# Two LayerNorms normalised on GpSimd, a last bias added by TensorE, and new orders on five engines

## The chip, the cores and the metric

The kernel runs on one Trainium2 chip, on all 8 of its cores. Each core takes four of the 32 batches, with 128 tokens of 256 channels each, and shares nothing with the others. The metric is the device time of the slowest core in microseconds. In this text PE is TensorE (matrix products; PEld is its weight loads), DVE is VectorE, ACT is ScalarE, POOL is GpSimd and SP is SyncE, which issues the DMAs.

## The reference

A stream `x` of 32 x 128 x 256 goes through four blocks. Each reads a LayerNorm of the stream and adds its output, times the tanh of a gate, to the stream. `ctx` is a second input of the same shape.

```python
x = x + tanh(g_xattn[0]) * retention(layernorm(x), ctx, ctx, Wq, Wk, Wv)     # a: no softmax, rotary, decay mask
x = x + tanh(g_ffn[0])   * experts(layernorm(x), Wg, bg, We, be)             # b: 8 experts, best 2 per token
x = x + tanh(g_xattn[1]) * attention(ctx, layernorm(x), ctx, ...)            # c: 16 heads, softmax
x = x + tanh(g_ffn[1])   * mixed_attention(layernorm(x), ...)                # d, e: per batch, 2 of 4 sets of Wq, Wk, Wv

def layernorm(x):        return (x - mean(x)) / sqrt(var(x) + 1e-5)
def mixed_attention(h):  # weights of the batch from its mean token
    w = top_two_softmax(relu(mean(h) @ Wg1 + bg1) @ Wg2 + bg2)
    q, k, v = (h @ sum(w[e] * W[e]) + sum(w[e] * b[e]) for W, b in (q, k, v))
    return softmax(q k' / 4) v @ Wo + bo
```

## The kernel before

Everything of a core stays in its SBUF. All inputs are packed in one array `data`, which twenty DMAs of SP fill by parts: the stream (`x0` to `x2`), the transposed context (`ctxt0` to `ctxt2`), the weights, and `masks`, a part with the identity, the decay mask, the gates and small biases. All arithmetic is in fp32; an expert product is made of three passes over halves of the numbers (`we_h`, `we_l`, `b_th`, `b_tl`).

The work is cut into steps named `stage_step.batch`. For each engine a string of the table `SCHEDULE` lists its steps, and the engine issues them strictly in this order; an instruction that must wait holds all behind it. What a step waits for is written in the step itself, as semaphores (`after(...)`). `BANK` gives each product of TensorE one of eight PSUM banks, and a product waits until the former user of its bank has been read.

The steps that matter here:
- The norm of a stage `k` (a, b, c or d): `k_st`, `k_ag` on VectorE (statistics to mean and variance, tile `k_mv`); `k_ve`, `k_rs` on GpSimd (variance plus epsilon, power -0.5, tile `k_rstd`); `k_sh` on VectorE (minus mean times that, `k_nmr`); `k_nm` on ScalarE (multiply and add over 128x256, tile `k_xn`, L419); `k_tr` on TensorE (transposes, L781), copied to SBUF by ScalarE.
- Stage a: `a_q`, `a_k`, `a_v`, `a_r` (scores), `a_o`. VectorE and GpSimd turn queries and keys.
- Stage b: `b_g` (gate logits), `b_g0` to `b_w4` on VectorE with the exponential `b_e` on ScalarE (L361), giving `b_wt`; `b_w` on TensorE transposes it (L897); `b_be` is the bias of the experts, `b_m0` to `b_m3` are the expert products, two experts each, added by VectorE in the steps `b_m0a` to `b_m3b` (L671).
- Stages c and e, the two attentions: `q` and `k` products, `s` (scores, L808), `m0` to `m3` (row maxima on VectorE, L678), `mt` (their transpose), `u` (scores less the maximum, L817 and L820), `p0` to `p3` (exponentials on ScalarE, L369), `v` (L830), `z0` to `z3` (transposes and reciprocal on VectorE, tiles `ty`, `rz`, `zy`, `yt`), `o` (output product) and a residual on VectorE. `c_k` products and their copies `c_km` (L383) need only the context.
- Stage d: `d_tr`, `d_h`, `d_lg` (logits), the top two and their shares on VectorE, `d_c0a` to `d_c2a` on ScalarE and `d_c0b` to `d_c2b` on VectorE (mixing of weights, tile `d_wx`, L490 and L769), then `d_q`, `d_k`, `d_v`.
- `e_yb` on ScalarE adds the mixed bias of the values to `e_yt` (L466), and `e_o` multiplies by `Wo`.
- `warm` and `idle` are products of a tile of zeros, which nobody reads. An `idle` step is two of them, a pair. The order holds 18 pairs: four before the first transposes, one behind them, five in stages c and d, eight near the end.

`c_xb`, `d_xb` on GpSimd prepare residuals, and `c_vp` copies the values of stage c from the context. The part `masks` is loaded first.

Of the kernel before, what the change touches and what calls it, by code (L numbers as in the profile page):

```python
# [8 lines left out]
ALU = mybir.AluOpType  # L9
# [52 lines left out]
        c_tr.2 idle.5 c_s.1 c_q.2 c_v.0 c_s.2 idle.6 c_mt.1 c_tr.3 c_u.1 c_o.0 c_q.3 c_mt.2 c_v.1 c_s.3 c_u.2 d_tr.0 c_o.1 d_h.0
        d_lg.0 c_v.2 c_mt.3 idle.7 idle.8 idle.9 d_tr.1 c_u.3 c_o.2 d_h.1 d_q.0 d_lg.1 d_k.0 c_v.3 d_v.0 e_s.0 d_tr.2 c_o.3
        d_h.2 d_k.1 d_lg.2 d_q.1 d_v.1 e_s.1 e_mt.0 d_tr.3 e_u.0 d_h.3 d_k.2 d_v.2 d_lg.3 d_q.2 e_v.0 e_mt.1 e_s.2 e_u.1 e_o.0
        d_k.3 d_q.3 e_v.1 e_mt.2 e_s.3 e_u.2 d_v.3 idle.10 idle.11 e_mt.3 e_v.2 e_u.3 e_o.1 idle.12 idle.13 e_v.3 e_o.2 idle.14
# [8 lines left out]
        d_k.0 d_nm.2 d_v.0 d_i.1 d_c1a.1 d_tr.2 d_c2a.1 d_c0a.1 d_k.1 d_q.1 d_i.2 d_e.2 d_v.1 d_nm.3 e_mt.0 d_c1a.2 d_tr.3
        d_c2a.2 d_c0a.2 e_p0.0 e_p1.0 e_p2.0 e_p3.0 d_k.2 d_e.3 d_q.2 d_v.2 e_mt.1 d_i.3 d_c1a.3 e_yb.0 d_c0a.3 e_p0.1 e_p1.1
        e_p2.1 e_p3.1 d_k.3 d_q.3 d_c2a.3 e_mt.2 e_p0.2 e_p1.2 e_p2.2 e_p3.2 e_yb.1 e_mt.3 d_v.3 e_p0.3 e_p1.3 e_p2.3 e_p3.3
        e_yb.2 e_yb.3
# [997 lines left out]
```

## Time and profile before

| | |
|---|---|
| median of 3 runs | 131.44 us (131.42 to 131.54) |
| the profiled execution | 132.72 us; slowest core 130.0 us, fastest 128.4 us |
| TensorE, page of the profile | 120.3 us busy, 93% of the span, 1312 instructions |
| VectorE | 99.0 us, 76% |
| ScalarE | 73.2 us, 56% |
| GpSimd | 35.3 us, 27% |
| loads and stores | 10.14 MB in DMAs of SP, the loads up to about 36 us |

```profile
PE   5999999999899999999899989999799989989980
```

This row is the busy share of TensorE in tenths in 40 slices of the span. The span runs from the first to the last instruction of the slowest core; the execution's time has 2.7 us around it. An engine that is busy is not always useful: zero matmuls count as busy. A timeline row gives start, length, engine, line, operation, output and inputs, number of instructions merged, and in brackets the idle time before it and what ended it. A chain row gives the same without the operation.

### The profile page before, as it was taken

The numbers are of one execution on the slowest core, as the hardware profiler recorded it, in microseconds if no ns is written. First come the engines' busy times: TensorE is split into PE (matmuls) and PEld (weight loads), VectorE is DVE, ScalarE is ACT, GpSimd is POOL, SyncE is SP. The second block draws the span as 40 slices with busy tenths as digits, with TensorE's granted clock in tenths as the row PEclk, the third lists the DMA queues.
The fourth block names the chain that finished last, engine by engine and source line by source line (L and its number), as shares of the span: only waits on it lengthen the run. The fifth ranks groups of instructions, "written<-read, shape, count | busy, mean of one in ns | idle before, by whom it ended". The sixth has DMA issues, their size and how long they took to land.

```text
span 129.8 us, 3747 instructions; the slowest of 8 cores (128.4 to 130.0 us)
## 1 busy us (share of the span) xinstructions
PE 120.3 (93%) x1312; PEld 101.0 (78%) x1312; DVE 99.0 (76%) x314; ACT 73.2 (56%) x186; POOL 35.3 (27%) x79
## 2 busy tenths in 40 slices
PE   5999999999899999999899989999799989989980
PEld 2699999988788788788669768896768878778770
DVE  1323898957699999988998697969989799885341
ACT  0832626999622053333646474998689979584520
POOL 6223768693420406020220806020110002000200
PEclk9999999999999999999999999999999999999999
DMA  4899999998600000000000000000000001000111
GB/s 103 144 233 290 288 326 325 349 360 303 253 8 0 0 0 0 3 5 0 0 5 0 5 0 0 8 0 0 8 0 0 5 3 42 4 0 5 40 40 40
DMA packets 3473, 10.36 MB, mean 80 GB/s; under 512 B 384, under 2 KB 1536, under 8 KB 3328
## 3 DMA queue, kind: packets, MB, share of 16 engines
q1 hardware_dynamic: 3456, 10.14, 25.4%
q8 instruction: 10, 0.16, 0.6%
q14 instruction: 7, 0.06, 0.2%
HBM read 9.62 MB, written 0.52 MB: 78 GB/s over the span
## 4 chain that ended last, share of the span: by engine, by line
PE 68%; ACT 12%; DVE 10%; issue 7%; DVEq 1%; ACTq 0%
PE bank L776 48%; PE bank L830 6%; PE bank L808 5%; PE bank L817 5%; ACT c_km L383 4%; ACT data L369 3%; DVE e_smx L678 3%; PE bank L781 2%; ACT we_h L354 1%; PE bank L820 1%; ACT e_km L383 1%; DVE e_zy L711 1%; DVE e_yt L718 1%; ACT b_xn L419 1%; DVE e_ty L699 1%
## 5 line engine op out<-in xcount | busy, mean ns | idle before, releaser
L369 ACT ACTIVATE data<-bank 128x512 f32<-128x512 f32 x32 | 16.7, 604 | 7.5 <-PE bank L820 7.5
L671 DVE SCALAR_TENSOR_TENSOR data<-bank,b_wt,data 128x256 f32<-128x256 f32 x32 | 15.4, 480 | 1.1
L776 PE MATMUL bank<-idle 128*128 128x128 f32 (+1 forms) x76 | 14.2, 341 | 1.4 <-DVE idle L613 1.4
L776 PEld LDWEIGHTS bank<-idle 128*128 128x128 f32 x76 | 11.5, 222 | 4.0 <-issue 2.4
L287 POOL TENSOR_TENSOR e_xb<-data,gbo 128x256 f32<-128x256 f32 x4 | 2.9, 726 | 33.8 <-DVE e_out L517 25.6
L776 PE MATMUL bank<-data 128*128 128x128 f32 (+1 forms) x80 | 11.9, 296 | 0.0
L776 PE MATMUL bank<-we_h,b_th 128*128 128x512 f32 x32 | 11.3, 434 | 0.0
L678 DVE TENSOR_REDUCE e_smx<-bank 128x4 f32<-128x512 f32 x16 | 10.4, 678 | 0.7 <-PE bank L808 0.5
L776 PEld LDWEIGHTS bank<-data 128*128 128x128 f32 x80 | 10.5, 191 | 0.4
L678 DVE TENSOR_REDUCE c_smx<-bank 128x4 f32<-128x512 f32 x16 | 10.2, 673 | 0.1
L776 PE MATMUL bank<-we_l,b_th 128*128 128x512 f32 x32 | 10.1, 396 | 0.0
L776 PE MATMUL bank<-we_h,b_tl 128*128 128x512 f32 x32 | 10.0, 395 | 0.0
L776 PE MATMUL bank<-d_t,d_wx 128*128 128x128 f32 x64 | 8.8, 284 | 0.7 <-DVE d_wx L769 0.7
L769 DVE SCALAR_TENSOR_TENSOR d_wx<-data,d_r,d_wx 128x512 f32<-128x512 f32 x12 | 8.8, 747 | 0.3 <-ACT d_wx L490 0.2
L490 ACT ACTIVATE d_wx<-data,d_r 128x512 f32 x12 | 8.3, 722 | 0.9 <-DVE d_r L576 0.7
L776 PEld LDWEIGHTS bank<-d_t,d_wx 128*128 128x128 f32 x64 | 7.7, 191 | 1.1 <-issue 0.8
L776 PEld LDWEIGHTS bank<-we_l,b_th 128*128 128x128 f32 x32 | 6.0, 189 | 1.4
L776 PEld LDWEIGHTS bank<-we_h,b_tl 128*128 128x128 f32 x32 | 6.0, 188 | 1.5
L419 ACT ACTIVATE c_xn<-data,c_nmr,c_rstd 128x256 f32<-128x256 f32 x4 | 2.4, 602 | 8.1 <-DVE c_nmr L537 8.1
L383 ACT ACTIVATE e_km<-bank,d_bx,data 128x128 f32<-128x128 f32 x16 | 6.1, 473 | 1.3 <-PE bank L776 1.3
L817 PE MATMUL bank<-e_qt,e_km 32*128 32x128 f32 x128 | 5.9, 294 | 0.4 <-DVE e_smx L678 0.4
L817 PEld LDWEIGHTS bank<-c_qt,c_km 32*128 32x128 f32 x128 | 5.2, 186 | 1.2 <-issue 1.2
(164 smaller groups left out, 291.0 us busy)
## 6 DMA issues: line engine op xcount, KB each, us to landing
data<-packed SPq DMA_DIRECT2D x1, 3456.0 KB, 23.1
data<-packed SPq DMA_DIRECT2D x6, 512.0 KB, 12.6
data<-packed SPq DMA_DIRECT2D x7, 256.0 KB, 7.9
data<-packed SPq DMA_DIRECT2D x4, 128.0 KB, 5.4
out<-e_out SPq DMA_DIRECT2D x4, 128.0 KB, 2.0
data<-packed SPq DMA_DIRECT2D x1, 384.0 KB, 9.1
data<-packed SPq DMA_DIRECT2D x1, 176.5 KB, 2.5
```

The source lines that it names most:

```text
L287: return nc.gpsimd.tensor_tensor(dst, a, b, ALU.add)
L369: nc.scalar.activation(pt[s][g][:, :, :], tiles(psum(f"{s}_u{g}", t)), ACT.Exp).then_inc(sem[f"{s}_u.free"], 1)
L383: last = nc.scalar.activation(km[s][t % len(km[s])][:, m, odd], psum(step, t)[:, m * P:(m + 1) * P], ACT.Identity, bias=bk[:, odd, m:m + 1 ...
L419: nc.scalar.activation(xn[:, :], stream[t], ACT.Identity, bias=nmr[k][now][:, 0:1], scale=rstd[k][now][:, 1:2]).then_inc(sem[f"{k}_xn_done ...
L490: nc.scalar.activation(d_wx[:, j], c["wx"][:, bass.ds(chosen[t][0] * (3 * KT * D) + j * KT * D, KT * D)], ACT.Copy, scale=top["d"]["r"][no ...
L671: nc.vector.scalar_tensor_tensor(stream[t], psum(s[:4], t)[:, i * D:(i + 1) * D], b_wt[now][:, e:e + 1], stream[t], ALU.mult, ALU.add).the ...
L678: nc.vector.tensor_reduce(mx[k][now][:, GH * g:GH * (g + 1)], tiles(psum(f"{k}_s{g}", t)), axis=AX.X, op=ALU.max, negate=True).then_inc(se ...
L769: nc.vector.scalar_tensor_tensor(d_wx[:, j], w, share, d_wx[:, j], ALU.mult, ALU.add).then_inc(sem[f"d_c{j}"], 1)
L776: return nc.tensor.matmul(dst, lhs, rhs, start=k == 0, stop=k == last)
L808: ins = nc.tensor.matmul(psum(f"{s}_s{g}", t)[:, m * D:(m + 1) * D], qt[s][t % TWO][rows(g), m], km[s][t % len(km[s])][rows(g), m].rearran ...
L817: nc.tensor.matmul(psum(f"{s}_u{g}", t)[:, j * P:(j + 1) * P], km[s][t % len(km[s])][rows(g), j // 2, j % 2], qt[s][t % TWO][rows(g), j // ...
L830: ins = nc.tensor.matmul(out_of[rows(g), j // 2, :, j % 2], vp[s][t % TWO][:, h], pt[s][g][:, j].rearrange("p (q a) -> p q a", a=BLK), sta ...
```

## The change

**The norms of stages c and d.** The steps `c_sh`, `d_sh` (VectorE) and `c_nm`, `d_nm` (ScalarE) are gone. GpSimd gets `c_nm` and `d_nm`, one operation that subtracts the mean and multiplies by the power, with one value per partition for each. The norms of a and b stay as they are.

**The last bias.** For batch 3 the bias step `e_yb` is gone. A product `f_b` of the bias column, repeated over 128 columns, with `Wo` starts the bank, and `f_o` adds the product of `e_yt` and `Wo` to it.

**The orders.** All five strings of `SCHEDULE` and the table `BANK` are new. There are ten zero pairs instead of 18: five before the first transposes, two in stages c and d, three near the end. The first loads of SP were `masks x0 ctxt0 x1 wq0 wk0 x2 ctxt1 wv0 turn`, now they are `x0 wv0 x1 masks ctxt0 ctxt1 wk0 x2 wq0 turn`; `ctx` is the last.

```diff
 SCHEDULE = {
     "pe": """
-        warm.0 idle.0 idle.1 idle.2 idle.3 a_tr.0 idle.4 a_q.0 a_tr.1 a_k.0 a_q.1 a_k.1 a_v.0 a_v.1 a_tr.2 a_k.2 a_q.2 a_tr.3
+        warm.0 idle.0 idle.1 idle.2 idle.3 idle.4 a_tr.0 a_v.0 a_v.1 a_tr.1 a_k.0 a_k.1 a_q.0 a_q.1 a_tr.2 a_k.2 a_k.3 a_r.0
...
     "sp": """
-        in_masks.0 in_x0.0 in_ctxt0.0 in_x1.0 in_wq0.0 in_wk0.0 in_x2.0 in_ctxt1.0 in_wv0.0 in_turn.0 in_ctxt2.0 in_rows.0
+        in_x0.0 in_wv0.0 in_x1.0 in_masks.0 in_ctxt0.0 in_ctxt1.0 in_wk0.0 in_x2.0 in_wq0.0 in_turn.0 in_ctxt2.0 in_we0.0
...
+INTO = {"f_o": "f_b"}
...
 def products(step):
+    if step in INTO:
+        return []
...
 def bank_of(product, t):
+    if product == "e_o" and t == NB - 1:
+        product = "f_b"
...
 def released(product, t):
+    if product == "f_b":
+        return "e_o.free", NB
...
+                if s[2:] == "nm":
+                    k = s[0]
+                    xn = {"c": c_xn, "d": d_xn}[k]
+                    after(pool, f"{k}_rstd_done", t + 1)
+                    after(pool, f"{k}_tr.full", t)
+                    nc.gpsimd.tensor_scalar(xn[:, :], stream[t], mv[k][now][:, 0:1], rstd[k][now][:, 1:2], ALU.subtract,
+                                            ALU.mult).then_inc(sem[f"{k}_xn_done"], 1)
...
-                if s[2:] == "nm":
+                if s[2:] == "nm" and s[0] in "ab":
                     k = s[0]
-                    xn = {"a": a_xn, "b": b_xn, "c": c_xn, "d": d_xn}[k]
+                    xn = {"a": a_xn, "b": b_xn}[k]
...
+                if s == "f_b":
+                    after(pe, "d_bx", 2 * (t + 1))
+                    after(pe, "e_v.full", NB)
+                    for k in range(KT):
+                        ins = nc.tensor.matmul(psum(s, t)[:, 0:D], d_bx[t][:, 3 * KT + k:3 * KT + k + 1].broadcast_to([P, P]), wo[:, k],
+                                               start=k == 0, stop=False)
+                if s == "f_o":
+                    after(pe, "e_y_done", NB)
+                    for k in range(KT):
+                        ins = nc.tensor.matmul(psum("f_b", t)[:, 0:D], yt["e"][now][:, k], wo[:, k], start=False, stop=k == KT - 1)
+                    ins.then_inc(sem["e_o.full"], 1)
```

**Three places in the order.** The first is TensorE ahead of the transpose of the first gate weights (the row with input `b_wt`). The rows with `we_h` and `we_l` are expert products, three rows each. Before:

```order
L781 MATMUL bank<-data,b_xn 128x128 x2
L776 MATMUL bank<-a_qt,a_kt 128x128 x2
L776 MATMUL bank<-we_h,b_th 128x512 x2
L776 MATMUL bank<-we_h,b_tl 128x512 x2
L776 MATMUL bank<-we_l,b_th 128x512 x2
L781 MATMUL bank<-data,b_xn 128x128 x2
L776 MATMUL bank<-data,b_t 128x8 x2
L776 MATMUL bank<-a_v,a_ret 128x256
L776 MATMUL bank<-data,b_t 128x8 x2
L897 MATMUL bank<-data,b_wt 128x128
```
and after:

```order
L791 MATMUL bank<-data,b_t 128x8 x2
L791 MATMUL bank<-a_v,a_ret 128x256 x2
L796 MATMUL bank<-data,b_xn 128x128 x2
L791 MATMUL bank<-we_h,b_th 128x512 x2
L791 MATMUL bank<-we_h,b_tl 128x512 x2
L791 MATMUL bank<-we_l,b_th 128x512 x2
L791 MATMUL bank<-we_h,b_th 128x512 x2
L791 MATMUL bank<-we_h,b_tl 128x512 x2
L791 MATMUL bank<-we_l,b_th 128x512 x2
L912 MATMUL bank<-data,b_wt 128x128
```
Before, four expert products of batch 0 stood ahead of the gate's transpose, the last of them in this piece; now two do, and the other two went behind it. The logits (8 columns) of batches 1 and 2 went behind it too, and the pieces of stage a that stood between the expert products went ahead of them.

The second place is GpSimd in the norms of stage d; `L310` and `L314` are the two steps of a norm (`L317` and `L321` after), `e_xb` and `c_xb` are residuals, `c_vp` is the value copy. Before, from the second residual on:

```order
L287 TENSOR_TENSOR e_xb<-data,gbo 128x256
L310 TENSOR_TENSOR d_rstd<-d_mv,eps 128x1
L314 TENSOR_TENSOR d_rstd<-d_rstd,eps 128x1
L287 TENSOR_TENSOR c_xb<-data,gbc 128x256
L310 TENSOR_TENSOR d_rstd<-d_mv,eps 128x1
L314 TENSOR_TENSOR d_rstd<-d_rstd,eps 128x1
L310 TENSOR_TENSOR d_rstd<-d_mv,eps 128x1
L314 TENSOR_TENSOR d_rstd<-d_rstd,eps 128x1
```
and after:

```order
L294 TENSOR_TENSOR e_xb<-data,gbo 128x256
L317 TENSOR_TENSOR d_rstd<-d_mv,eps 128x1
L321 TENSOR_TENSOR d_rstd<-d_rstd,eps 128x1
L294 TENSOR_TENSOR c_xb<-data,gbc 128x256
L328 TENSOR_SCALAR d_xn<-data,d_mv,d_rstd 128x256
L317 TENSOR_TENSOR d_rstd<-d_mv,eps 128x1
L321 TENSOR_TENSOR d_rstd<-d_rstd,eps 128x1
L328 TENSOR_SCALAR d_xn<-data,d_mv,d_rstd 128x256
L317 TENSOR_TENSOR d_rstd<-d_mv,eps 128x1
L321 TENSOR_TENSOR d_rstd<-d_rstd,eps 128x1
L328 TENSOR_SCALAR d_xn<-data,d_mv,d_rstd 128x256
```
Each norm has got a third row with the normalised tile `d_xn`, and the one of batch 1 stands behind a residual.

The third place is the end of TensorE's order, from the output product of batch 1 on; `e_yb` is attention output with bias, `e_yt` without, `e_vp` are values. Before:

```order
L776 MATMUL bank<-data,e_yb 128x256 x2
L776 MATMUL bank<-idle 128x128 x4
L830 MATMUL bank<-data,e_vp 32x4x32 x16
L776 MATMUL bank<-data,e_yb 128x256 x2
L776 MATMUL bank<-idle 128x128 x8
L776 MATMUL bank<-data,e_yb 128x256 x2
```
and after:

```order
L791 MATMUL bank<-data,e_yb 128x256 x2
L791 MATMUL bank<-idle 128x128 x4
L845 MATMUL bank<-data,e_vp 32x4x32 x16
L791 MATMUL bank<-data,e_yb 128x256 x2
L969 MATMUL bank<-data,d_bx 128x256 x2
L791 MATMUL bank<-idle 128x128 x2
L975 MATMUL bank<-data,e_yt 128x256 x2
```
Four zero pairs ahead of the last product became the product of the bias and one pair, and the last product reads `e_yt`.

## Rows read from the trace of the kernel before

**Rows 1.** Cores: span, mean granted clock of TensorE.
```profile
core 3: 130.0 us, clock 1.000
```
**Rows 2.** Stretches: length, busy of PE, PEld, DVE, ACT, POOL, clock, DMA share, GB/s.
```profile
11.30:60.00 48.70, 47.65 (x297) 40.43 (x300) 40.38 (x142) 23.57 (x58) 21.21 (x41) 1.00 0.48 156
60.00:110.00 50.00, 46.87 (x716) 39.14 (x709) 43.62 (x135) 36.21 (x97) 9.34 (x17) 1.00 0.01 2
```
**Rows 3.** The same for the tile `idle` alone: PE, PEld, DVE.
```profile
60.00:110.00 50.00, 2.83 (x20) 2.52 (x20) 0.00 (x0) 1.00 0.01 2
110.00:127.10 17.10, 4.05 (x32) 4.04 (x32) 0.00 (x0) 1.00 0.07 24
```
**Rows 4.** Chain that ended last: start us, us, engine, tile, line.
```profile
39.75 6.06 PE bank L776 x26
...
79.90 1.34 PE bank L776 x12
...
124.65 0.46 DVE e_yt L718
125.13 0.40 ACT e_yb L466
...
125.83 0.14 issue
125.96 1.12 PE bank L776 x4
```
**Rows 5.** Timeline of GpSimd: start, us, operation, [idle before <-releaser].
```profile
28.11 2.39 POOL L341 TENSOR_SCALAR c_vp<-data 128x256 f32<-128x256 f32 x2
...
73.65 0.86 POOL L341 TENSOR_SCALAR c_vp<-data 128x256 f32<-128x256 f32 x1
...
93.69 0.75 POOL L310 TENSOR_TENSOR d_rstd<-d_mv,eps 128x1 f32<-128x1 f32 x1 [7.01 <-DVE d_mv L533]
```
**Rows 6.** Timeline of VectorE, fourth norm of batch 3.
```profile
93.44 0.18 DVE L533 BATCH_NORM_AGGREGATE d_mv<-d_stats 128x2 f32<-128x6 f32 x1
...
93.64 0.75 DVE L769 SCALAR_TENSOR_TENSOR d_wx<-data,d_r,d_wx 128x512 f32<-128x512 f32 x1
...
96.06 0.21 DVE L537 TENSOR_SCALAR d_nmr<-d_rstd,d_mv 128x1 f32<-128x1 f32 x1
```
**Rows 7.** Timeline of ScalarE, the same norm.
```profile
96.31 0.60 ACT L419 ACTIVATE d_xn<-data,d_nmr,d_rstd 128x256 f32<-128x256 f32 x1
```
**Rows 8.** Groups of GpSimd: count, busy us, mean ns, idle before.
```profile
L314 POOL TENSOR_TENSOR d_rstd<-d_rstd,eps 128x1 f32<-128x1 f32 x4 | 2.2, 558 | 0.3
...
L310 POOL TENSOR_TENSOR c_rstd<-c_mv,eps 128x1 f32<-128x1 f32 x4 | 0.8, 190 | 11.5 <-DVE c_mv L533 11.5
```
**Rows 9.** Timeline of TensorE, start.
```profile
6.56 0.38 PE L781 MATMUL bank<-data,a_xn 128*128 128x128 f32 x2
...
8.01 1.16 PE L776 MATMUL bank<-a_t,data 128*128 128x128 f32 x8 [0.62 <-DMA data<-packed]
```
**Rows 10.** Timeline, ScalarE and TensorE, ahead of the gate's transpose.
```profile
24.69 2.90 ACT L383 ACTIVATE c_km<-bank,data 128x128 f32<-128x128 f32 x8
27.45 2.04 ACT L354 ACTIVATE we_h<-data 128x1024 fp32r<-128x1024 f32 x2
...
33.33 0.38 ACT L361 ACTIVATE b_e<-b_mx,b_n 128x1 f32<-128x1 f32 x1
...
36.04 0.30 PE L897 MATMUL bank<-data,b_wt 128*128 128x128 f32 x1 [0.61 <-DVE b_wt L595]
```
**Rows 11.** Timeline, GpSimd and VectorE, the same microsecond.
```profile
35.15 0.72 POOL L328 TENSOR_TENSOR b_tl<-b_t,b_th 128x256 fp32r<-128x256 f32 x1 [0.32 <-ACT b_th L354]
35.15 0.74 DVE L595 TENSOR_TENSOR b_wt<-b_w 128x8 f32<-128x8 f32 x1
```
**Rows 12.** Stretches of core 0 at its end, columns as in rows 2.
```profile
126.00:128.00 2.00, 0.00 (x0) 0.00 (x0) 0.27 (x1) 0.00 (x0) 0.00 (x0) 1.00 0.19 66
128.00:130.00 2.00, 0.00 (x0) 0.00 (x0) 0.00 (x0) 0.00 (x0) 0.00 (x0) 0.54 0.00 0
```

More of the change, by code:

```diff
@@ L62 @@
[L62 to L65, printed above, removed]
@@ L66 @@
-        idle.15 idle.16 idle.17 e_o.3
+        warm.0 idle.0 idle.1 idle.2 idle.3 idle.4 a_tr.0 a_v.0 a_v.1 a_tr.1 a_k.0 a_k.1 a_q.0 a_q.1 a_tr.2 a_k.2 a_k.3 a_r.0
+        a_tr.3 a_q.2 c_k.0 a_o.0 a_r.1 c_k.1 a_r.2 a_o.1 a_q.3 c_k.2 c_k.3 b_tr.0 a_v.2 a_v.3 a_r.3 b_g.0 a_o.2 a_o.3 b_tr.1
+        b_m1.0 b_m0.0 b_w.0 b_tr.2 b_g.1 b_be.0 b_g.2 b_m2.0 b_m0.1 b_m2.1 b_m3.0 b_w.1 b_tr.3 b_m1.1 b_w.2 b_be.1 b_g.3 b_be.2
+        b_m3.1 b_m0.2 c_tr.0 b_m2.2 c_q.0 b_m1.2 c_s.0 b_m0.3 b_w.3 c_tr.1 b_m3.2 b_be.3 c_q.1 c_mt.0 b_m1.3 c_s.1 b_m2.3 c_u.0
@@ L67 @@
+        c_tr.2 b_m3.3 c_q.2 c_mt.1 c_v.0 c_s.2 c_u.1 c_tr.3 c_o.0 c_q.3 c_v.1 c_s.3 c_mt.2 c_u.2 d_tr.0 c_o.1 d_h.0 c_mt.3
+        d_lg.0 c_v.2 c_u.3 d_tr.1 c_o.2 d_h.1 d_v.0 d_lg.1 d_k.0 c_v.3 d_q.0 d_tr.2 idle.5 idle.6 c_o.3 d_h.2 e_s.0 d_k.1 d_q.1
+        d_v.1 d_lg.2 d_tr.3 e_s.1 e_mt.0 d_h.3 e_u.0 d_lg.3 d_k.2 d_q.2 e_v.0 e_mt.1 d_v.2 e_u.1 e_s.2 d_k.3 d_q.3 e_v.1 e_mt.2
+        e_s.3 e_u.2 d_v.3 e_o.0 e_mt.3 e_v.2 e_u.3 e_o.1 idle.7 idle.8 e_v.3 e_o.2 f_b.3 idle.9 f_o.3
     """,
     "act": """
-        select.0 gates.0 a_nm.0 a_tr.0 a_nm.1 a_tr.1 a_nm.2 a_v.0 a_v.1 a_tr.2 a_nm.3 a_tr.3 a_v.2 a_v.3 we_hi0.0 b_nm.0
@@ L74 @@
[L74 to L77, printed above, removed]
+        a_nm.0 gates.0 select.0 a_nm.1 a_tr.0 a_v.0 a_v.1 a_tr.1 a_nm.2 a_nm.3 a_tr.2 we_hi0.0 a_tr.3 c_k.0 c_k.1 we_hi1.0
@@ new lines @@
+        b_nm.0 c_k.2 b_tr.0 c_k.3 a_v.2 b_hi.0 a_v.3 b_nm.1 b_e.0 we_hi2.0 b_tr.1 we_hi3.0 b_hi.1 b_nm.2 b_w.0 b_tr.2 b_nm.3
+        b_e.1 b_e.2 b_hi.2 b_tr.3 b_w.1 b_w.2 b_e.3 b_hi.3 c_tr.0 c_q.0 b_w.3 c_tr.1 c_q.1 c_mt.0 c_p0.0 c_tr.2 c_p1.0 c_p2.0
+        c_p3.0 c_q.2 c_mt.1 c_p0.1 c_p1.1 c_tr.3 c_p2.1 c_p3.1 c_q.3 c_mt.2 c_p0.2 d_tr.0 c_p1.2 c_p2.2 c_p3.2 c_mt.3 d_e.0
+        d_i.0 d_c2a.0 d_c1a.0 d_tr.1 c_p0.3 c_p1.3 c_p2.3 c_p3.3 d_c0a.0 d_v.0 d_i.1 d_e.1 d_k.0 d_c1a.1 d_c2a.1 d_tr.2 d_q.0
@@ new lines @@
+        a_q.1 a_k.2 a_r.0 a_q.2 a_k.3 a_o.0 a_r.1 b_st.0 b_ag.0 we_lo0.0 a_o.1 b_sh.0 b_st.1 a_r.2 b_ag.1 a_q.3 we_lo1.0 b_sh.1
+        setup_rows.0 a_r.3 b_g0.0 b_g1.0 b_g2.0 a_o.2 b_g3.0 b_w0.0 b_st.2 b_w1.0 a_o.3 b_ag.2 b_w2.0 b_st.3 b_w3.0 b_sh.2
+        b_w4.0 b_ag.3 we_lo2.0 we_lo3.0 b_be.0 b_sh.3 b_m0a.0 b_g0.1 b_g0.2 b_m0b.0 b_g1.1 b_g1.2 b_m1a.0 b_g2.1 b_m1b.0 b_g2.2
+        b_w0.1 b_g3.1 b_g3.2 b_w1.1 b_m2a.0 b_w2.1 b_m2b.0 b_w3.1 b_w0.2 b_w4.1 b_w1.2 b_w2.2 b_w3.2 b_m3a.0 b_m3b.0 b_w4.2
@@ L107 @@
+        in_wk1.0 in_q1.0 in_we1.0 in_we2.0 in_we3.0 in_rows.0 in_mix.0 in_ctx.0 e_out.0 e_out.1 e_out.2 e_out.3
     """,
@@ L111 @@
 BANK = {
[7 rows of a table removed]
[7 rows of a table added]
+    "f_b": "0", "f_o": "",
 }
 FOUR = ("c_s", "c_u", "e_s", "e_u")
+INTO = {"f_o": "f_b"}
 def steps(engine):
@@ L129, in products @@
 def products(step):
+    if step in INTO:
+        return []
     return [f"{step}{g}" for g in range(NG)] if step in FOUR else [step]
 def bank_of(product, t):
+    if product == "e_o" and t == NB - 1:
+        product = "f_b"
     if product in BANK:
-        return BANK[product].split()[t]
+        banks = BANK[product].split()
+        return banks[t % len(banks)]
     return BANK[product[:-1]].split()[t][int(product[-1])]
```

49 lines of the change are left out of this document (20 added, 29 removed), and 14 rows, old and new, of the table BANK.

## The prediction

> **What bounds the kernel now.** I read the cores first: core 3 is the slowest at 130.0 us [rows 1], and the profiled execution took 132.72 us, so 2.7 us lie around the span. The sum below is made against 132.72; the median of the runs shown, 131.44, is 1.28 lower, and I carry the difference over to it unscaled. The stretches came second [rows 2]: TensorE is busy 47.65 of 48.70 us from 11.3 to 60 and 46.87 of 50.00 from 60 to 110. No other engine is near that: VectorE has 43.62 of 50.00 in the second stretch, ScalarE 36.21. But part of TensorE's time is zero matmuls, so the third view was the same stretches for the idle tile alone [rows 3]: 2.83 us from 60 to 110 and 4.05 after it; from 11.3 to 60 its order holds none. TensorE's useful work is thus gapless up to 60 us, but for 1.05, and leaves 3.13 + 2.83 = 5.96 us unused from 60 to 110. These are waits for other engines, partly filled. That is all a better order can win there. The chain of waits was last [rows 4]: after 124.65 us it is a relay of single operations, last transpose on VectorE, bias on ScalarE, two-part product on TensorE, residual, store.
>
> **The change, part by part.**
>
> *Last bias through TensorE.* Before, the transpose ends at 124.65 + 0.46 = 125.11, ScalarE adds the bias, and the output product starts at 125.96: 0.85 us [rows 4]. Now the product waits for the transpose itself. A direct handover costs TensorE's own start after a wait, 0.14 in the row ahead of the product, and about 0.01 for the signal: 0.15. Gain 0.85 - 0.15 = 0.70. The bias product itself (four 128x256 records, about 1 us like any such product) runs where four zero pairs stood, under the last transposes; without that cover it would cost about 1.0. ScalarE's first half of the bias ended at 125.13 + 0.40 = 125.53 and the product came 0.43 later; if that much follows the transpose too, the gain is only 0.4. That is the bound below, 0.85 the one above.
>
> *Zero matmuls.* Three pairs take 1.34 us [rows 4], 0.45 a pair. Five stood between 60 and 110, two remain; two before the fourth maxima's transpose give way to the output product of batch 0, two before the last attention product remain, four before the end become the bias product and one pair. A pair in front of a wait costs nothing, so their removal alone I cost at nothing: what hid them is the wait behind them.
>
> *Normalisation on GpSimd.* It removes eight ScalarE operations of 0.60 us [rows 7], 4.8 in all, eight VectorE ones of 0.21 [rows 6], and two handovers. The price on GpSimd is not in the trace; nearest is its scalar operation on as many elements: 0.86 us alone, and 2.39 for two, 1.20 each, at the worst place [rows 5]; at the other end stands the 0.60 of ScalarE. I take 0.86. The path for batch 3 of the fourth norm now: statistics end 93.44 + 0.18 = 93.62, the shift starts only at 96.06, behind other VectorE work, the normalised rows end at 96.31 + 0.60 = 96.91, 3.29 us in all [rows 6, 7]. After: 0.19 + 0.56 + 0.86 [rows 5, 8], with 0.1 for each of three starts, about 1.9. So the transposes behind each norm can start some 1.4 us earlier where VectorE's or ScalarE's queue was the delay, and about 0.4 earlier where it was not. Queued behind the new operation on GpSimd are the next residual base and the next value copy; GpSimd is busy 9.34 us of the 50.00 [rows 2], so they can take 0.9. ScalarE loses up to 4.8 us of its 36.21 there.
>
> *Orders, start.* First transposes at 6.56, first product that waits for data at 8.01 [rows 9]. The constants with the identity are now fourth of the loads instead of first: 688 KB issued up to them, where the query weights ended a run of 816 KB and landed at 8.01. In proportion the identity is there near 7.0, 0.5 later than used before. But what TensorE has done when it reaches the third transposes is the same six products, and their last operand, the query weights, now ends a run of 1712 KB; that the keys and values of two batches, about 3.6 us of products, stand ahead of it covers this. Gain 0, between -1 and +0.5.
>
> *Orders, first gate.* The gate's transpose starts only at 36.04, after a wait of 0.61, because ScalarE's exponential ended at 33.33 + 0.38 = 33.71, behind key copies and conversions [rows 10]. In the new order TensorE has only two expert products ahead of that transpose, not four; four and a bias product of 0.46 take 6.06 [rows 4], so 1.4 each. By my reckoning of ScalarE's queue (four key steps of 2.90 / 2, one conversion of 1.02 [rows 10], two norms of 0.60, small copies, from 18.9 on) the exponential ends at 29.5, and with the 36.04 - 33.71 = 2.3 us between it and the transpose the transpose can go at 31.8, when the two products end at about 32.2. TensorE loses about 1.1 us before, waiting for values and conversions, and wins what it lost from 11.3 to 60, up to 1.05 [rows 2]. Sum 0, between -1.0 and +3.0: that is the least certain wait.
>
> *Orders, 60 to 110.* Of the 5.96 us unused, two pairs (0.9) are kept. Of the other 5.0 I take 2.1, somewhat under a half: the earlier norms and the freed ScalarE attack the waits that a norm or a ScalarE copy ended, but VectorE, busy 43.62 of 50.00, keeps its maxima, reciprocals and mixing, and the waits for those stay. Bounds 0 and -5.0.
>
> *What GpSimd and VectorE do to each other.* A 128x1 addition on GpSimd took 0.75 [rows 5], where four of its kind average 0.19 [rows 8], while VectorE mixed weights: it ended with the mixing, 94.44 against 93.64 + 0.75 = 94.39 [rows 6]. And an addition of only eight columns on VectorE took 0.74 beside a GpSimd operation of 0.72 that started with it [rows 11]. So either can hold the other for the length of its operation. I charge 0.4 us on the path.
>
> The Trainium skill states this in "SBUF — State Buffer" (section "Who interferes with whom"): one pair of ports is shared by VectorE and GpSimd, the first to start holds it, the other waits. By that rule, the two rows agree, and each new GpSimd operation could hold a weight mixing that starts during it; its price would be that of the second rival below.
>
> **Sum.** -0.70 (end) + 0 (start) + 0 (first gate) - 2.1 (60 to 110) + 0.4 (mutual holding) = -2.4 us: 132.72 becomes 130.3, and on the median 131.44 - 2.4 = **129.0 us**.
>
> **Rivals.**
>
> *A. Only the end gains.* TensorE is full, and the waits from 60 to 110 only move, since VectorE's chain of maxima, reciprocals and mixing sets them. For it: VectorE is busy 87% there [rows 2]. Against: the waits before the transposes of a norm are real. It gives 131.44 - 0.7 = 130.7, or 130.3 with a little from ScalarE.
>
> *B. GpSimd and VectorE hold each other up: slower.* Eight operations of 0.86 are 6.9 us in which VectorE cannot mix weights, scale attention outputs or add shares, and twelve mixings of 0.75 in which GpSimd cannot normalise. VectorE has 6.4 us free from 60 to 110. If half of the 6.9 falls on such operations and reaches TensorE (3.4), and nothing of the 2.1 is won, the time is 131.44 - 0.7 + 3.4 = 134.1; with a third it is 133. It decides once more than 2.8 us of holding reach the path. Against: 0.86 and 0.72 beside a VectorE that is 87% busy show that most of its operations don't hold GpSimd.
>
> *C. The first gate runs dry: no gain or a little slower.* If the gate weights of batch 0 come at 35 as before, TensorE stands about 3 us behind two products. Then +3.0 - 2.4: 132.0. For it: the exponential stood behind 2.90 us of key copies before. Against: those copies now start five us earlier.
>
> *D. The reordering does much more.* If nearly all unused time goes (-5.0) and the gate's start pays at once: 131.44 - 0.7 - 4.5 = 126.2 to 127.
>
> *E. The clock.* On core 0 TensorE does nothing from 126 on; the granted clock is 1.00 to 128 and 0.54 in the last stretch [rows 12], so mostly at the lower of the two levels, 1.2 instead of 2.4 GHz, after more than 2 us of nothing. With fewer zero matmuls a longer gap may arise; I expect none over 1.2 us. Each 5 us of products at half clock would cost up to 5. The Trainium skill, "TensorE: Matmul & The Clock Gate" (section on the clock gate), says that an idle array falls to 1.2 GHz; the last row agrees, and it is the reason to doubt the removal. In numbers of the rows: 129.0 + 5 = 134.
>
> **How the numbers follow.** The forecast and its neighbourhood (127.8 to 130.2) 0.45, A 0.2, D 0.14, B 0.08, C 0.09, E 0.04. This kernel's measurement tells about 0.2%, 0.26 us, from no change. Faster holds the forecast, A, D and a bit of C: 0.81. Slower: B, E and most of C: 0.13. The rest, 0.06, is the same. The likeliest is 129.0. The range goes from 126.9, in D, to 131.3, which takes A in and leaves B, the worse half of C and E out.
>
> **What would show it.** The relay: last transpose to output product under 0.3 us. The norms: statistics to normalised rows near 1.9 us, the GpSimd operation 0.8 to 1.0. TensorE from 11.3 to 60 full but for a wait of about 1 us near 28; the first gate's transpose at 32 to 33. Unused time plus zero matmuls from 60 to 110 near 3.9 us. The last output product at about 123.6 instead of 125.96. It would be wrong if the first gate waits over 2 us, if GpSimd's normalisation takes over 1.3 us, or if the granted clock leaves 1.00 before the last product.

## The result, and the profile after it

The changed kernel takes 127.2 us where the kernel before takes 131.5 beside it on the same chip: the ratio is 0.967, with a 95% interval of 0.965 to 0.969, so 4.3 us are gone where the forecast had 2.4. The time lies inside the range given (126.9 to 131.3) but in the part that rival D had, not near 129.0. Two of its five executions took 141 us, with two or four cores of one die at a clock of about 0.83; executions of that kind are left out of the ratios here.

The profiled execution took 127.19 us. The slowest core of the changed kernel (span, mean granted clock):

```profile
core 4: 125.4 us, clock 0.998
```

The slowest span fell from 130.0 [rows 1] to 125.4 us. From the page of the changed kernel, busy time of the engines and TensorE's row of 40 slices:

```profile
PE 116.1 (93%) x1284; PEld 96.2 (77%) x1284; DVE 96.6 (77%) x306; ACT 66.7 (53%) x176; POOL 46.8 (37%) x87
...
PE   5997999999999999999999978799998999989990
```

TensorE's share is the same 93%, but of a shorter span, and less of it is zeros. GpSimd has taken on 11.5 us (35.3 before), ScalarE has lost 6.5 (73.2) and VectorE 2.4 (99.0). The share of the busiest engine thus says nothing about the gain. What does is a ledger of TensorE between two instructions that both kernels have: the first transposes and the last attention scores, `e_s.3`. Stretches of the kernel before (length, busy of PE, PEld, DVE, ACT, POOL, clock, DMA share, GB/s):

```profile
6.56:60.00 53.44, 51.64 (x331) 44.04 (x332) 41.75 (x148) 24.94 (x61) 22.25 (x44) 1.00 0.52 165
60.00:111.85 51.85, 48.48 (x751) 40.26 (x743) 44.89 (x138) 38.06 (x102) 9.50 (x17) 1.00 0.02 5
```

The same stretches for the tile `idle` alone (PE, PEld, DVE):

```profile
6.56:60.00 53.44, 0.78 (x6) 0.53 (x4) 0.00 (x0) 1.00 0.52 165
60.00:111.85 51.85, 2.83 (x20) 2.52 (x20) 0.00 (x0) 1.00 0.02 5
```

The changed kernel's stretches, those of [rows 2] among them:

```profile
11.30:60.00 48.70, 47.75 (x340) 40.10 (x338) 43.03 (x148) 20.92 (x53) 26.58 (x45) 1.00 0.47 155
7.48:60.00 52.52, 51.57 (x365) 43.49 (x363) 43.74 (x152) 23.81 (x63) 26.58 (x45) 1.00 0.50 163
60.00:107.98 47.98, 44.78 (x697) 37.34 (x690) 40.87 (x126) 34.05 (x94) 15.16 (x21) 1.00 0.01 3
60.00:110.00 50.00, 46.80 (x752) 39.36 (x749) 42.82 (x130) 34.99 (x97) 15.16 (x21) 1.00 0.01 2
```

And its tile `idle` alone, with the first stretch of [rows 3]:

```profile
7.48:60.00 52.52, 0.16 (x2) 0.00 (x0) 0.00 (x0) 1.00 0.50 163
60.00:107.98 47.98, 1.06 (x8) 0.97 (x8) 0.00 (x0) 1.00 0.01 3
60.00:110.00 50.00, 1.06 (x8) 0.97 (x8) 0.00 (x0) 1.00 0.01 2
```

Idle time plus zeros is length less busy time plus the idle tile. Up to 60 us that was 53.44 - 51.64 + 0.78 = 2.58 and is 52.52 - 51.57 + 0.16 = 1.11; behind 60 it was 51.85 - 48.48 + 2.83 = 6.20 and is 47.98 - 44.78 + 1.06 = 4.26. The rest of the shortening, from 105.29 to 100.50 us, is useful work that no longer lies ahead of the last scores: 100.12 - 3.60 = 96.52 was done there before, 96.35 - 1.22 = 95.13 now.

| from the start to the last residual's start | before, core 3 | after, core 4 | difference | difference of the means of all eight cores |
|---|---|---|---|---|
| first transposes | 6.56 | 7.48 | +0.92 | 7.25 to 7.70: +0.45 |
| idle and zeros up to 60 us | 2.58 | 1.11 | -1.47 | 1.72 to 0.64: -1.08 |
| idle and zeros from 60 to the last scores | 6.20 | 4.26 | -1.94 | 6.20 to 4.22: -1.98 |
| useful work ahead of the last scores | 96.52 | 95.13 | -1.39 | 96.01 to 95.02: -0.99 |
| last scores to the last residual | 15.25 | 14.44 | -0.81 | 15.26 to 14.43: -0.83 |
| sum (rounded terms) | 127.10 | 122.42 | -4.69 | 126.44 to 122.01: -4.43 |

The two slowest cores are different ones, and they differ up to 60 us for other reasons than the change: before, core 3 began its transposes earliest of all eight (6.56, the latest at 7.96) and lost most to idle time. So I read the causes from the last column, the same sums for every core. Its -4.43 is near the 4.3 of the runs. The 1.28 us that the profiled execution of the kernel before took above its median lie mostly outside its span (2.7 us around it, where most other runs of that kernel have 1.9 to 2.0), and the ledger does not hold them.

The end, as the chain of waits of the changed kernel has it (start, us, engine, tile, line):

```profile
120.75 0.46 DVE e_yt L733
121.20 0.04 issue
121.25 1.15 PE bank L975 x4
...
122.42 0.48 DVE e_out L532
```

From the end of the last transpose (121.21) to the output product are 0.04 us, where there were 0.85 [rows 4]. And the start and the first gate, in TensorE's and ScalarE's timeline (start, us, engine, line, operation, idle before):

```profile
12.65 2.05 PE L791 MATMUL bank<-a_t,data 128*128 128x128 f32 x16 [0.86 <-DMA data<-packed]
...
31.52 0.27 PE L912 MATMUL bank<-data,b_wt 128*128 128x128 f32 x1
...
28.14 0.37 ACT L376 ACTIVATE b_e<-b_mx,b_n 128x1 f32<-128x1 f32 x1
```

The gate's transpose starts at 31.52 without a wait, where it was at 36.04 after 0.61 [rows 10], and the exponential ends at 28.51. The wait of 0.86 ahead of 12.65, for the query weights, is nearly all that this core's TensorE is idle from 11.3 to 60: 48.70 - 47.75 = 0.95. Of the other seven cores two wait there, 0.55 and 0.48 us.

GpSimd's new operation is longer than I had it. Its timeline (start, us, operation, idle before):

```profile
71.76 1.49 POOL L328 TENSOR_SCALAR d_xn<-data,d_mv,d_rstd 128x256 f32<-128x256 f32 x1
...
84.55 1.73 POOL L328 TENSOR_SCALAR d_xn<-data,d_mv,d_rstd 128x256 f32<-128x256 f32 x1
90.62 0.19 POOL L317 TENSOR_TENSOR d_rstd<-d_mv,eps 128x1 f32<-128x1 f32 x1 [4.33 <-DVE d_mv L548]
...
91.55 1.23 POOL L328 TENSOR_SCALAR d_xn<-data,d_mv,d_rstd 128x256 f32<-128x256 f32 x1
```

Six of the eight take 1.23 us. Beside the two longer ones, VectorE's timeline has:

```profile
71.89 0.42 DVE L726 TENSOR_TENSOR c_zy<-c_ty,c_rz 128x256 f32<-128x256 f32 x1
...
84.43 0.75 DVE L784 SCALAR_TENSOR_TENSOR d_wx<-data,d_r,d_wx 128x512 f32<-128x512 f32 x1 [0.17 <-ACT d_wx L505]
```

For batch 3 of stage d the path from the end of the statistics (90.36 + 0.17 = 90.53, VectorE) to the normalised rows is 92.78 - 90.53 = 2.25 us, against 3.29 before [rows 6, 7].

### The profile page after: what moved, and what is told of

Its sections match the earlier page's. It is cut to its first block, busy times and chain, and to the rows that moved or that the text cites. A ratio compares the mean times of both kernels' runs of the same rounds, so it can differ in the third digit from the quotient of the medians.

```text
span 125.4 us, 3676 instructions; the slowest of 8 cores (124.2 to 125.4 us)
## 1 busy us (share of the span) xinstructions
PE 116.1 (93%) x1284; PEld 96.2 (77%) x1284; DVE 96.6 (77%) x306; ACT 66.7 (53%) x176; POOL 46.8 (37%) x87
## 4 chain that ended last, share of the span: by engine, by line
PE 67%; DVE 12%; DMA 6%; issue 6%; SPq 3%; DVEq 2%; ACT 0%
PE bank L791 48%; DMA data<-packed 6%; PE bank L823 5%; DVE e_smx L693 4%; PE bank L845 4%; PE bank L832 4%; SPq L285 3%; PE bank L796 2%; DVE d_wx L784 2%; DVEq L762 1%; PE bank L835 1%; PE bank L975 1%; PE bank L980 1%; DVE e_zy L726 1%; DVE e_yt L733 0%
## 5 line engine op out<-in xcount | busy, mean ns | idle before, releaser
L791 PE MATMUL bank<-idle 128*128 128x128 f32 (+1 forms) x44 | 8.9, 357 | 1.4 <-DVE idle L628 1.4
L791 PEld LDWEIGHTS bank<-idle 128*128 128x128 f32 x44 | 6.6, 214 | 3.6 <-issue 2.1
L784 DVE SCALAR_TENSOR_TENSOR d_wx<-data,d_r,d_wx 128x512 f32<-128x512 f32 x12 | 8.7, 742 | 0.3 <-ACT d_wx L505 0.2
L398 ACT ACTIVATE c_km<-bank,data 128x128 f32<-128x128 f32 x16 | 6.1, 472 | 1.7 <-PE bank L791 1.7
L832 PE MATMUL bank<-c_qt,c_km 32*128 32x128 f32 x128 | 6.0, 301 | 0.8 <-ACT c_mxt L369 0.6
```

The lines of the kernel that those rows point to most:

```text
L398: last = nc.scalar.activation(km[s][t % len(km[s])][:, m, odd], psum(step, t)[:, m * P:(m + 1) * P], ACT.Identity, bias=bk[:, odd, m:m + 1 ...
L784: nc.vector.scalar_tensor_tensor(d_wx[:, j], w, share, d_wx[:, j], ALU.mult, ALU.add).then_inc(sem[f"d_c{j}"], 1)
L791: return nc.tensor.matmul(dst, lhs, rhs, start=k == 0, stop=k == last)
L832: nc.tensor.matmul(psum(f"{s}_u{g}", t)[:, j * P:(j + 1) * P], km[s][t % len(km[s])][rows(g), j // 2, j % 2], qt[s][t % TWO][rows(g), j // ...
```

## The experiments

Two theories stood at first, which the quoted expectations set side by side: that the gain beyond the bias is the new orders' alone, and that it is the shorter path and the lighter ScalarE of the new norms. The later runs price single moves. Ratios are against the kernel before on the same chip, in brackets the 95% interval; one thousandth is 0.13 us. The changed kernel, run once more beside the second group, gave:

> The changed kernel unaltered, run beside the other three so that they share a chip. All theories: 3.3% under the kernel before, as measured (ratio 0.967).

Measured: 0.966 [0.963, 0.970], 127.27 us. The gain repeats.

**The norms alone.** The kernel before, with the norms of c and d on GpSimd and its orders kept otherwise.

```diff
 pool:  ... c_ve.0 c_rs.0
+       c_nm.0            (and so for c_nm.1 to d_nm.3)
 act:
-       c_nm.0 ... d_nm.3
 dve:
-       c_sh.0 ... d_sh.3
```

> The kernel before with only the norms of stages c and d moved to GpSimd, each right behind its power, all else in the old order. Theory N (the freed ScalarE and VectorE and the shorter path pay by themselves): 0.5 to 1.5 us faster, 130.0 to 131.0. Rival O (the gain is in the orders; GpSimd's operation of 1.23 us uses up what the handovers gave): within 0.3 us of 131.45. Rival H (GpSimd and VectorE hold each other): slower by over 0.3 us.

Measured: 1.000 [0.997, 1.002]. Nothing. In its stretch from 60 to 110 us ScalarE has lost 3.1 us (36.21 in rows 2), and TensorE is as idle as before.

```profile
60.00:110.00 50.00, 46.60 (x714) 39.18 (x715) 43.62 (x131) 33.13 (x90) 15.61 (x23) 1.00 0.01 2
```

Its timeline of TensorE:

```profile
76.55 1.10 PE L777 MATMUL bank<-data,c_yt 128*128 128x256 f32 x4 [0.24 <-DVE c_yt L719]
...
78.47 0.36 PE L777 MATMUL bank<-data,d_h 128*128 128x8 f32 x2 [0.47 <-DVE d_h L736]
```

TensorE waits for the same tiles by the same lengths: in the kernel before, the wait for `d_h` is 0.47 too and the one for `c_yt` 0.23. An order that was written round those waits keeps them. (That the order is the reason is read from these rows and from the later runs, in which the same norms are worth something in the new order.)

**The bias alone.** The kernel before, with `f_b` and `f_o` and the three late pairs gone.

```diff
 pe:
-       idle.14 idle.15 idle.16 idle.17 e_o.3
+       f_b.3 idle.14 f_o.3
```

> The kernel before with only the last bias moved to TensorE and one zero pair in place of four ahead of the last product. All theories: the relay from last transpose to output product shrinks from 0.85 to about 0.04 us as in the changed kernel, so 0.75 to 0.85 us faster, 130.6 to 130.7. If the zero pairs mattered for the clock, the granted clock would fall before the last product and the gain be smaller.

Measured: 0.991 [0.988, 0.994], so -1.1 us, between -0.7 and -1.5. The expectation lies inside, at its small end. In the profiled execution no core's mean clock is under 0.996, with one zero pair in place of four.

**The bias back.** The changed kernel with the bias on ScalarE again.

```diff
 pe:
-       e_o.2 f_b.3 idle.9 f_o.3
+       e_o.2 idle.9 idle.10 idle.11 e_o.3
 act:
+       e_yb.3
```

> The changed kernel with the last bias back on ScalarE and three zero pairs ahead of the last product. All theories: 0.8 us slower than the changed kernel, 128.0; the chain ends with transpose, ScalarE's bias, product as before. Anything under 127.5 would say that the relay is not what sets the end.

Measured: 0.975 [0.971, 0.978], 1.0 us over the changed kernel (0.0074 of 131.4), 0.2 more than expected and within the interval. Its chain has the old relay again: last transpose, then ScalarE, and 0.86 us from the end of one (122.07) to the product, 0.82 more than in the changed kernel.

```profile
121.61 0.46 DVE e_yt L722
122.09 0.40 ACT e_yb L470
...
122.79 0.14 issue
122.93 1.12 PE bank L780 x4
```

**The norms back, all, of c, of d.** The changed kernel, its TensorE order kept, with the norms returned to VectorE and ScalarE at the places nearest to the old ones: all eight, those of c, those of d.

```diff
 act:   d_tr.0 c_p1.2 c_p2.2 c_p3.2 c_mt.3 d_e.0 d_i.0
+       d_nm.1
 dve:   ... d_i.0
+       d_sh.1
 pool:
-       d_nm.1            (and so for the others)
```

> The changed kernel with the norms of stages c and d back on VectorE and ScalarE, each at the place in the orders where its input was ready in the changed kernel's trace. Theory N: 1 to 2 us slower than the changed kernel, 128.2 to 129.2. Rival O: within 0.4 us of it, 126.8 to 127.6. Rival H: faster than it, under 126.8.

Measured: only two of six executions had all cores near full clock, so no ratio with an interval stands. These two, 129.34 and 129.40, are 0.979 of the kernel before, about 1.6 us over the changed kernel, as theory N had it. In the other four (131.35 to 131.9, and 143.1 with two more cores at 0.82) one or two single cores had a mean clock of 0.974. The 0.979 says too that the new orders and the new bias keep 2.7 of the 4.3 us without the norms.

> The changed kernel with only the norms of stage c back on VectorE and ScalarE. The changed kernel's trace leaves ScalarE idle 4.90 us ahead of the first exponentials and more before, so its 0.60 us operations have room there. Theory P (the norms pay only where ScalarE is crowded, in stages d and e): within 0.4 us of the changed kernel, 126.9 to 127.7. Rival Q (the whole loss of undoing both norms, 1.2% or 1.6 us, spreads over both): 0.6 us or more slower, over 127.9.

Measured: 0.969 [0.967, 0.972], 0.3 to 0.4 us over the changed kernel, with intervals that overlap.

> The changed kernel with only the norms of stage d back on VectorE and ScalarE. Theory P: 1.2 to 1.8 us slower than the changed kernel, 128.4 to 129.1, with waits for the copies of the d transposes and for the fourth normalised tile. Rival Q: 0.6 to 0.9 us slower.

Measured: 0.977 [0.975, 0.980], 1.3 to 1.4 us over it, with intervals that don't. TensorE's timeline of core 0 shows the place; the other cores have these waits too, within 0.02 us:

```profile
89.32 0.58 PE L784 MATMUL bank<-d_pool,data 128*128 128x1 f32 x4 [0.41 <-ACT d_t L483]
...
94.41 0.41 PE L789 MATMUL bank<-data,d_xn 128*128 128x128 f32 x2 [0.35 <-ACT d_xn L427]
```

Both waits are for ScalarE, which has the norm and the copy of the transposes (`d_t`) in its queue again. The last transposes of stage d come at 93.7 to 94.4 on the eight cores, where the changed kernel has them at 92.1 to 93.3. So the norms of d are worth 1.3 us *in the new order*; the norms of c, alone, show 0.3 to 0.4 there, which the intervals do not tell from nothing; and both together gave nothing in the old order. Neither of the two first theories had this.

The ratio holds four of the seven executions. In the other three, 131.5 to 131.6 us, a single core had a mean clock of 0.974; the profiled one, whose core 0 the rows show, is of these. The clock of that core fell behind the place:

```profile
95.00:97.00 2.00, 1.75 (x21) 1.36 (x21) 1.08 (x5) 1.28 (x8) 0.00 (x0) 1.00 0.00 0
97.00:98.00 1.00, 0.76 (x16) 0.79 (x16) 1.00 (x5) 1.00 (x3) 0.00 (x0) 0.62 0.00 0
98.00:104.00 6.00, 6.00 (x61) 5.80 (x54) 3.96 (x13) 4.07 (x10) 0.00 (x0) 0.50 0.01 3
```

Core 0 took 129.8 us where the other seven cores, with the same waits and a clock of 0.999 or 1.000, took 125.9 to 126.6. Mean clocks of 0.974 on single cores stand in seven of the thirteen executions with the norms of d back, and in none of the kernel before or of the changed kernel. That the waits of those norms bring the clock into danger is likely by this count and not tested by itself. So 1.3 us is what undoing the norms of d costs where the clock holds.

**The early orders alone.** The kernel before, with the new loads, and stage a, the `c_k` products and the first gate in the new order up to `b_g.2`; behind that the old order. The bank table is mixed too: new for stage a and `c_k`, old for the rest.

```diff
 pe:
-       a_tr.0 idle.4 a_q.0 a_tr.1 a_k.0 ... b_m3.0 b_tr.2 b_g.1 a_o.3 b_g.2
+       idle.4 a_tr.0 a_v.0 a_v.1 a_tr.1 ... b_w.0 b_tr.2 b_g.1 b_be.0 b_g.2
```

> The kernel before, but all loads, stage a, the key products of stage c and the first gate (up to the bias of batch 0 and the logits of batch 2) in the order of the changed kernel; everything behind in the old order, old norms, old bias. Theory G (by the changed kernel's trace TensorE has no wait from 12.65 to 60 us where it had 1.05 before, and the earlier gate helps VectorE afterwards): 1.0 to 2.0 us faster than the kernel before. Rival L (the later orders alone carry the gain): within 0.5 us of the kernel before, since VectorE and TensorE then meet the old waits again.

Measured: 1.030 [1.026, 1.034], slower, by 3.9 us, which neither theory had expected. TensorE's timeline on core 0:

```profile
39.53 1.09 PE L770 MATMUL bank<-we_h,b_th 128*128 128x512 f32 x2 [1.90 <-POOL b_tl L322]
```

Stretches of that core about the place:

```profile
38.00:39.50 1.50, 0.00 (x0) 0.00 (x0) 1.10 (x10) 0.63 (x3) 1.50 (x3) 1.00 0.02 5
39.50:42.00 2.50, 2.47 (x6) 2.01 (x7) 2.50 (x11) 0.60 (x1) 1.29 (x3) 0.53 0.00 0
```

At the seam the rest of the old order wants the split of the next batch's rows (`b_tl`, GpSimd) 1.90 us before it is there. Cores 0 and 4, whose waits there were 1.90 and 2.10 us, then run at a lower granted clock and take 134.1 and 133.8 us; the other six waited 1.00 to 1.75, kept about 1.00, and took 131.5 to 132.3, still 1.8 to 3.5 us more than the same cores in the kernel before. The seam is not their only new wait. On core 5, in TensorE's timeline:

```profile
25.42 2.00 PE L770 MATMUL bank<-data 128*128 128x256 f32 x8 [0.92 <-ACT b_t L348]
33.02 0.44 PE L775 MATMUL bank<-data,b_xn 128*128 128x128 f32 x2 [0.37 <-ACT b_wtt L348]
```

The changed kernel has neither. Both come from the mixed bank table: `a_v.2` gets bank 1 right behind `b_tr.0`, and `b_tr.2` bank 5 right behind `b_w.0`, so that each waits until ScalarE has read its bank; in the changed kernel the two have different banks. So the test does not price the early order: it shows that half of one order spliced to half of another, banks and all, makes waits of its own. What the early part is worth alone stays open.

**The old loads.** The changed kernel with SP's loads in the old order.

```diff
 sp:
-       in_x0.0 in_wv0.0 in_x1.0 in_masks.0 in_ctxt0.0 in_ctxt1.0 in_wk0.0 in_x2.0 in_wq0.0
+       in_masks.0 in_x0.0 in_ctxt0.0 in_x1.0 in_wq0.0 in_wk0.0 in_x2.0 in_ctxt1.0 in_wv0.0
```

> The changed kernel with the load order of the kernel before. The value weights come ninth there and TensorE's second product needs them: by the rows of the kernel before they land near 12 us, where the changed kernel starts its value products at 7.8. Theory T (TensorE is full from there to 60 us, so every us of a late start is an us of time): 2 to 4 us slower. Rival: the waits of the middle absorb it: under 0.5 us slower.

Measured: 1.006 [1.003, 1.009], 5.1 us over the changed kernel, more than expected. TensorE's timeline on core 7:

```profile
12.14 3.78 PE L784 MATMUL bank<-data 128*128 128x256 f32 x8 [3.29 <-DMA data<-packed]
```

The stretch behind it on that core:

```profile
11.30:20.00 8.70, 7.86 (x38) 7.04 (x39) 1.21 (x5) 1.64 (x4) 2.08 (x5) 0.63 0.96 305
```

The value products wait 3.29 us for their weights. Cores 2 and 4 kept a clock of 1.000 and took 127.7 and 127.8 us, 3.1 and 2.4 more than the same cores of the changed kernel: that is the wait itself, and theory T's 2 to 4. The six others had 0.972 to 0.987 and took 129.6 to 130.9, so the clock costs 2 to 3 more, which neither theory had. Nothing later makes up for either.

**The output product of batch 0 back.** The changed kernel with `e_o.0` ahead of the last scores, with its bias on ScalarE and its residual, and two zero pairs in the slot it had, as it was before.

```diff
 pe:
-       d_k.3 d_q.3 e_v.1 e_mt.2 e_s.3 e_u.2 d_v.3 e_o.0 e_mt.3
+       d_k.3 d_q.3 e_o.0 e_v.1 e_mt.2 e_s.3 e_u.2 d_v.3 idle.7 idle.8 e_mt.3
```

> The changed kernel with the output product of batch 0, its bias and its residual moved back ahead of the last scores, and two zero pairs in the slot they leave, ahead of the transpose of the last maxima. Theory S (useful work put into a slot that had held zero pairs is a gain of its whole length, 0.97 us, upstream): 0.8 to 1.1 us slower than the changed kernel. Rival: TensorE waits upstream anyway and takes the product in a wait: within 0.3 us of the changed kernel.

Measured: 0.978 [0.974, 0.982], 1.4 to 1.5 us over the changed kernel. The product and the slot, in TensorE's timeline of the kernel before:

```profile
107.27 1.10 PE L776 MATMUL bank<-data,e_yb 128*128 128x256 f32 x4 [0.21 <-ACT e_yb L466]
...
115.18 1.05 PE L776 MATMUL bank<-idle 128*128 128x128 f32 x8
116.58 0.30 PE L952 MATMUL bank<-data,e_mxw 128*128 128x128 f32 x1 [0.35 <-DVE e_mxw L692]
```

and of the changed kernel, where the product stands in the slot and the wait behind it is the same:

```profile
111.31 1.03 PE L791 MATMUL bank<-data,e_yb 128*128 128x256 f32 x4
112.68 0.30 PE L980 MATMUL bank<-data,e_mxw 128*128 128x128 f32 x1 [0.34 <-DVE e_mxw L707]
```

The product, 0.97 us of TensorE, is the larger part of the 1.4 to 1.5. The rest is a wait that the changed kernel does not have, in TensorE's timeline:

```profile
105.79 2.05 PE L784 MATMUL bank<-d_t,d_wx 128*128 128x128 f32 x16 [0.53 <-ACT data L377]
```

It is for the exponentials of batch 1 on ScalarE, ahead of which the bias of batch 0 now stands.

**No late zeros.** The changed kernel without its last five zero pairs.

```diff
 pe:
-       ... idle.7 idle.8 e_v.3 e_o.2 f_b.3 idle.9 f_o.3     (and idle.5, idle.6)
+       ... e_v.3 e_o.2 f_b.3 f_o.3
```

> The changed kernel without its five zero pairs behind the start. If they only fill waits and the clock does not need them: within 0.2 us of the changed kernel, granted clock 1.00 to the last product. If one stands in the way: up to 0.5 us faster. If the clock falls: a granted clock under 1.00 in a stretch of the last 20 us and 1 us or more slower.

Measured: 0.968 [0.964, 0.972], the same as the changed kernel. The pairs become waits, as TensorE's timeline shows:

```profile
117.98 1.09 PE L838 MATMUL bank<-data,e_vp 128*32 128x128 f32 x32 [1.15 <-issue]
...
121.52 1.13 PE L968 MATMUL bank<-data,e_yt 128*128 128x256 f32 x4 [0.53 <-DVE e_yt L726]
```

The clock stays at 1.00 up to the last product, in the stretch that holds them:

```profile
110.00:122.60 12.60, 10.58 (x162) 8.01 (x157) 7.76 (x19) 5.83 (x14) 1.46 (x2) 1.00 0.10 33
```

**A late residual.** The changed kernel with VectorE's residual of batch 2 behind the last transpose instead of in front of it.

```diff
 dve:
-       e_z0.3 e_z1.3 e_o.2 e_z2.3 e_z3.3 e_o.3
+       e_z0.3 e_z1.3 e_z2.3 e_z3.3 e_o.2 e_o.3
```

> The changed kernel with one VectorE step moved: the residual of batch 2 goes behind the last transpose of batch 3, instead of ahead of its scaling. In the changed kernel it runs at 119.90 for 0.48 us and the scaling starts at 120.30, where the reciprocal ended at about 119.85. Theory R (the end is a relay and holds this residual): 0.3 to 0.45 us faster than the changed kernel, 126.8 to 126.9. Rival: the store of batch 2, issued later, delays the last store: no gain.

Measured: 0.965 [0.963, 0.967], 127.12 us. The intervals overlap with the changed kernel's, so a gain of up to 0.3 us is not shown by the times. Its chain of waits has changed, though:

```profile
119.09 1.06 PE bank L784 x4
120.15 0.87 PE bank L962 x4
121.02 0.44 PE bank L784 x4
121.46 0.88 PE bank L968 x4
```

VectorE is off it. The bias product (`L962`) and the zero pair ahead of the last product (the `L784` row at 121.02) now set the end, and by this chain the pair costs its 0.44 us. No run took it out here.

## Why the forecast was right and where it was wrong

The direction was right, and so were two mechanisms, the shorter relay at the end and fewer waits from 60 us on. The size was not: -4.3 against -2.4, since two gains that the sum had at nothing came on top. That the time still lies in the range is owed to its lower bound, which was rival D's, and D's reason is not what happened. By the prediction's own steps, with the differences of the ledger's last column:

- **Last bias, -0.70.** Held. The relay fell by 0.81 in the trace and the whole end by 0.83; alone the edit gave -1.1 (0.7 to 1.5), and undoing it in the new order cost 1.0. The handover is 0.04 us and not 0.15; the bound of 0.85 was the nearer one.
- **Zero matmuls, 0.** Held for the pairs that stand before a wait (without the last five, the same time).
- **The product that took a pair's place, costed at nothing.** This is the step that failed most. I let two pairs of zeros "give way to" the output product of batch 0, and asked only what the zeros cost; and I wrote of the 5.96 us unused from 60 to 110 that they are "all a better order can win there". But the product left a full stretch of TensorE, where it cost its whole length, for a slot that was idle anyway: 0.97 us. It is the whole -0.99 of useful work ahead of the last scores; the records of TensorE there, zeros aside, are 1056 before and 1052 now, and the four are the product's. Putting it back cost 1.4 to 1.5, with the wait that its old place now makes.
- **Start, 0.** The first transposes are 0.45 later in the mean of the cores, as much as one zero pair, and the fifth pair now stands ahead of them. No core's trace has a wait there, before or after, so the delay is not the late identity from which I had worked out my 0.5. The pair counts on both sides, +0.45 at the start and as much less among the zeros behind it. What is left of start and middle together is +0.45 - 1.08 = -0.63, of idle time that went, where I had forecast 0. The load order under the new products is not free: with the old loads they take 5.1 us more. The prediction's reason, that products stand in front of the late query weights, is right on five of eight cores; on three TensorE still waits 0.48 to 0.86 us for them.
- **First gate, 0.** The transpose came at 31.52, forecast 31.8, and the exponential ended at 28.51, forecast 29.5. The wait that I held least certain did not come: rival C is out. Nor did the 1.1 us of waiting "for values and conversions" ahead of it, which I had set against the 1.05 to be won [rows 2]: from 12.65 to 60 core 4 is now idle for under 0.1 us. So the cost was the wrong one of the two, and most of the gain stayed; this is the -0.63 above.
- **60 to 110, -2.1.** -1.98 up to the last scores. Right in size, though the 2.1 was chosen, "somewhat under a half", and not worked out, so part of that is luck. Unused time plus zeros in the announced stretch is 50.00 - 46.80 + 1.06 = 4.26, announced 3.9. The causes are finer than forecast: undoing the norms of d costs 1.3 us, undoing those of c 0.3 or so, within the noise, and in the old order the two together were worth nothing.
- **Normalisation on GpSimd, 0.86 us.** 1.23. I took the nearest row, a scalar operation of as many elements, but that one has a constant where this has a value per partition twice. The path of 1.9 us was not reached: 2.25 in batch 3. For batch 0, behind the value copy, it is 3.45 (69.80 to 73.25). Two of the eight, 1.49 and 1.73, pass the 1.3 that I had given as a sign of being wrong. It cost the sum nothing, since GpSimd has only 15.16 us of work in the 50 from 60 on, and no transpose of a norm waits there.
- **Mutual holding, +0.4.** It exists and did not reach the path. The 1.73 us operation began at 84.55, while VectorE mixed weights from 84.43 to 85.18; it is 0.50 longer than the others, about what was left of the mixing. The 1.49 began at 71.76, 0.13 before VectorE's scaling (71.89), and is 0.26 longer, while the scaling took its usual 0.42. Two of eight are stretched, and TensorE waits for neither. Rival B is out. The Trainium skill, "SBUF — State Buffer" (section "Who interferes with whom"), has the shared port pair as an exclusive lock of the one that issues first. The first row agrees with it; in the second GpSimd began first by the trace, and yet it is the one that got longer.

Rival A (130.7) fell with the 3.4 us of idle time and zeros that went. Rival D gave nearly the right time (126.2 to 127), but by another sum: the unused time did not go "nearly all", 4.26 of 6.20 us is still there behind 60. The clock of rival E stayed at 1.00 up to the last product.

With the product's 0.99, the 0.63 of start and middle, 0.13 more at the end and 0.12 less from 60 on, and the 0.4 for holding dropped, the prediction's sum is -2.4 - 0.99 - 0.63 - 0.13 + 0.12 - 0.4 = -4.43, the sum of the ledger's last column. What the edits give taken singly (0 and -1.1) leaves some 3 us: about 1.6 that the new orders give with the old norms (0.979 with the norms back, less the bias), and 1.3 to 1.6 that the norms add in them. One slip in the chances: B and E are 0.12, so the 0.13 for slower holds little of C and not most of it.
